# First patches loaded first, merged evictions and a moved norm in the second attention, and an earlier copy of turned rows in layer two

**Profiler page.** The page is one execution under the profiler, slowest core; times in us unless marked ns, Lnnn a source line. Parts: engine busy times, 40 slices in busy tenths (PEclk is TensorE's granted clock), DMA queues, the critical chain, the costliest instruction groups (busy, mean ns, idle before and its releaser), DMA issues. The chain is left out here.

```text
span 1226.2 us, 47279 instructions
## 1 busy us (share of the span) xinstructions
PE 1011.2 (82%) x17232; PEld 899.5 (73%) x17232; DVE 811.1 (66%) x2409; ACT 644.9 (53%) x1721; POOL 586.7 (48%) x780
## 2 busy tenths in 40 slices
PE   2899999984999999998924999999366999999960
PEld 1777777764999988897823787888266888888850
DVE  3788888875777555554524888888486785776543
ACT  2465666654424545554403777767432785666531
POOL 4788888860001466665651333333102455555551
PEclk9999999985999999999966655555555999999995
DMA  5011111104202344456322000000261663552235
GB/s 188 18 43 40 39 39 39 39 14 156 90 25 88 98 110 104 96 120 162 53 41 83 19 27 23 23 23 18 80 227 52 168 161 87 122 121 49 44 51 163
DMA packets 66356, 96.43 MB, mean 79 GB/s; under 512 B 10013, under 2 KB 51071, under 8 KB 65648
## 3 DMA queue, kind: packets, MB, share of 16 engines
q1 hardware_dynamic: 49344, 71.26, 18.2%
q0 software_dynamic: 16896, 23.60, 11.5%
HBM read 68.82 MB, written 29.03 MB: 80 GB/s over the span
## 5 line engine op out<-in xcount | busy, mean ns | idle before, releaser
L859 PE MATMUL m_bank<-m_xt_hl,m_w_hl 128*128 128x128 f16 x4080 | 261.9, 222 | 10.3 <-DVE m_xt_hl L1261 4.6
L859 PEld LDWEIGHTS m_bank<-m_xt_hl,m_w_hl 128*128 128x128 f16 x4080 | 241.1, 99 | 22.7 <-issue 17.5
L1051 POOL DMA_INDIRECT sum<-m_y,m_y_rows x86 | 141.0, 1639 | 165.4 <-DMA sum<-m_y,m_y_rows 100.2
L869 PE MATMUL m_bank<-m_w_hl,m_hid_hl 128*128 128x256 f16 x1740 | 207.3, 273 | 3.6 <-DVE m_y L1253 1.6
L869 PEld LDWEIGHTS m_bank<-m_w_hl,m_hid_hl 128*128 128x128 f16 x1740 | 166.4, 98 | 21.9 <-issue 1.8
L1235 DVE TENSOR_TENSOR m_hid_hl<-m_hidden,m_hid_hl 128x256 f16<-128x256 f32 x290 | 120.2, 423 | 67.5 <-ACT m_hid_hl L971 64.2
L965 ACT ACTIVATE m_hidden<-m_bank,m_b 128x128 f32<-128x128 f32 x328 | 100.2, 365 | 63.7 <-PE m_bank L859 61.3
L1220 DVE TENSOR_TENSOR m_hidden<-m_bank,m_gate 128x256 f32<-128x256 f32 x126 | 52.9, 422 | 98.7 <-ACT m_gate L958 98.0
L971 ACT ACTIVATE m_hid_hl<-m_hidden 128x256 f16<-128x256 f32 x208 | 86.5, 418 | 48.4 <-PE m_bank L869 34.2
L1037 POOL DMA_INDIRECT m_x<-x_split,m_idx x88 | 92.3, 1049 | 35.1 <-PE m_bank L850 17.8
L1037 POOL DMA_INDIRECT m_x<-x_split,plan_index x6 | 6.5, 1081 | 164.4 <-DVE plan_index L1204 152.0
(11 more groups left out here) (269 smaller groups left out, 2292.9 us busy)
## 6 DMA issues: line engine op xcount, KB each, us to landing
plan_w_stage<-experts SPq DMA_DIRECT2D x56, 256.0 KB, 5.2
plan_w_stage<-experts SPq DMA_DIRECT2D x32, 384.0 KB
a_x_in<-patches SPq DMA_DIRECT2D x32, 216.0 KB
x<-a_h SPq DMA_DIRECT2D x128, 37.0 KB
m_rows_in<-x SPq DMA_DIRECT2D x6, 640.0 KB, 6.7
x_split<-m_rows_split SPq DMA_DIRECT2D x6, 640.0 KB
sum<-x SPq DMA_DIRECT2D x1, 2496.0 KB
sum<-m_rows_in SPq DMA_DIRECT2D x19, 128.0 KB
```

The lines of the kernel that those rows point to most:

```text
L859: ins = nc.tensor.matmul(psH[k % NB][:, z, mm], up_w(b, a, z, c, 2 * k + mm), xt[:, r, c], start=i == 0, stop=i == 3 * DC - 1)
L869: ins = nc.tensor.matmul(psY, hid_hl[:, a, m], down_w(b, z, m), start=m == 0 and (a, z) == (0, 0), stop=m == HC - 1 and a == 1)
L1051: nc.gpsimd.indirect_dma_start(out=acc_rows, out_offset=bass.IndirectOffsetOnAxis(ap=y_rows[:, b:b + 1], axis=0), in_=y[:, b], in_offset=N ...
```

**Starting point.**

| what | us |
|---|---|
| median of three runs | 1231.71 |
| the profiled execution's own time | 1227.93 |
| its span | 1226.2 |
| TensorE matmuls, busy | 1011.2 (82%) |
| VectorE, busy | 811.1 (66%) |
| ScalarE, busy | 644.9 (53%) |
| GpSimd, busy | 586.7 (48%) |

**Task.**

```
c_q  = h @ W_DQ  + b_DQ        # 32 features
c_kv = h @ W_DKV + b_DKV       # 32 features
k_r  = h @ W_KR  + b_KR        # 32 features, shared by the heads
q    = [c_q @ W_UQ + b_UQ, c_q @ W_QR + b_QR]     # per head, 128 + 32
k    = [c_kv @ W_UK + b_UK, k_r]
v    = c_kv @ W_UV + b_UV
out  = softmax(q @ k.T / sqrt(160)) @ v @ W_O + b_O
h3   = layernorm(h + out)
```

**Patch.** The patches of the first pair are loaded ahead of all weights, and the loads for later stages move to the seventh step of the first attention. In the second expert layer the copy of the next tile's turned rows out of PSUM moves from the middle of VectorE's loop over parts to its start. In the second attention the keys, query latents and values of a pair, which had three tiles and three copies on each engine, become one tile (cat_hl) with one copy of high parts and one of low parts; their bias comes from one more matmul, and the products that read them take 128 rows, where the joined query weights have 97 columns and zeros elsewhere. The two context copies become one on each engine, and their bias is folded into the output bias. The addition of the norm's epsilon and the multiplication of the probabilities by their inverse sums move from VectorE to GpSimd, and one power serves both norms of a step. The shift of each norm is still taken on VectorE. Clearing of the input tile comes first, and the loads wait for it alone.

```diff
         def _(sp):
+            def load_pair(p, b4):
+                sp.dma_start(x_in[:, b4], io["patches"][bass.ds(p, 1)].rearrange("a k c n -> k (a c) n")).then_inc(S(f"x_in{b4}"), 16)
+
+            load_pair(0, 0)
...
             def step(st):
+                if isinstance(st.h, int) and (st.h, st.u) == (1, 2):
+                    later.load(sp, S("later_in"))
+                    plan.load(sp, S("later_in"))
+                    sp.dma_start(x1[TOKENS:ROWS, :], io["zero_rows"]).then_inc(S("dummy_out"), 16)
...
-                    sp.dma_start(x_in[:, b4], io["patches"][bass.ds(p, 1)].rearrange("a k c n -> k (a c) n")).then_inc(S(f"x_in{b4}"), 16)
+                    if not isinstance(p, int) or p > 0:
+                        load_pair(p, b4)
...
-                    if k == PARTS // 2 and not gated:
+                    if k == 0 and not gated:
                         turned(T + 1)
                     if k == PARTS - 1 and not start:
...
-        w_cat_hl = sb("w_cat_hl", [128, 2, DC, CAT], F16)
-        m_hl = sb("m_hl", [TOP + DL + 1, 2, NH, QK], F16)
...
+        w_cat_hl = sb("w_cat_hl", [128, 2, DC, 128], F16)
+        m_hl = sb("m_hl", [128, 2, NH, QK], F16)
...
+        b_cat_hl = sb("b_cat_hl", [LOW_ROW + 1, 128], F16)
...
+        stats = sb("stats", [128, 2, 6])
...
+        moments = sb("moments", [128, 2, 2, 2])
+        var_eps = sb("var_eps", [128, 2])
+        rstd = sb("rstd", [128, 2, 2])
+        shift = sb("shift", [128, 2, 2])
...
-        k_hl = sb("k_hl", [QK, 4, 2, PAIR], F16)
-        c_hl = sb("c_hl", [TOP + DL + 1, 2, 2, PAIR], F16)
-        v_hl = sb("v_hl", [128, 4, 2, DL], F16)
+        cat_hl = sb("cat_hl", [128, 4, 2, PAIR + DL], F16)
...
         psCV = ps("psCV", [128, PAIR + DL])
-        psC = psCV[0:CAT, 0:PAIR]
+        psC = psCV[:, 0:PAIR]
         psV = psCV[:, PAIR:]
         psO = ps("psO", [128, 512])
         psQ = [ps("psQ0", [QK, 2, NH // 2, SEQ]), ps("psQ1", [QK, 2, NH // 2, SEQ])]
         psS = ps("psS", [128, 512])
         scored = psS[0:TRIO, 0:6 * SEQ].rearrange("r (n k) -> r n k", n=6)
         psT = ps("psT", [128, 2, 3, 112], F16)
-        psM = ps("psM", [128, 512])
-
-        psA = [t[:, 0:DC * SEQ].rearrange("p (c q) -> p c q", c=DC) for t in (psM[:], psX[:].rearrange("p c n -> p (c n)"))]
+
+        psA = psMX[:, :, 0:DC * SEQ].rearrange("p i (c q) -> p i c q", c=DC)
...
+
+        def both(st, skew):
+
+            now = st.active(skew), st.active(skew + 6)
+            p, b, _, _ = st.item(skew if now[0] else skew + 6)
...
-            sp.wait_ge(S("zeroed"), 5)
+            sp.wait_ge(S("x_zeroed"), 1)
...
-            pe.wait_ge(S("zeroed"), 5)
+            pe.wait_ge(S("w_ready"), 4)
+            pe.wait_ge(S("bias_ready"), 4)
+            pe.wait_ge(S("zeroed"), 4)
...
                 by_image = lambda a, c: ht_hl[:, b, a, c].rearrange("p (i q) -> p i q", i=2)[:, :, 0:SEQ]
-                products(psC.rearrange("p (i q) -> p i q", i=2), lambda a, c: w_cat_hl[:, a, c], by_image, DC)
+                nc.tensor.matmul(psC, b_cat_hl[:], ones[:], start=True, stop=False)
+                products(psC.rearrange("p (i q) -> p i q", i=2), lambda a, c: w_cat_hl[:, a, c], by_image, DC, first=False)
                 products(psV, lambda a, c: ht_hl[:, b, a, c], lambda a, c: w_cat_hl[:, a, c, 0:DL], DC).then_inc(S("latent"), 1)
...
-                    ins = products(psQ[h // 4][:, :, h % 4], lambda a, c: m_hl[TOP:TOP + DL + 1, a, h],
-                                   lambda a, c: c_hl[TOP:TOP + DL + 1, b, a].rearrange("r (i q) -> r i q", i=2), 1)
+                    ins = products(psQ[h // 4][:, :, h % 4], lambda a, c: m_hl[:, a, h],
+                                   lambda a, c: cat_hl[:, b4, a, 0:PAIR].rearrange("r (i q) -> r i q", i=2), 1)
...
                     for i in range(2):
                         ins = products(psS[:, (2 * t + i) * SEQ:(2 * t + i + 1) * SEQ], lambda a, c: q_wide[:, b, a, i, at:at + 128],
-                                       lambda a, c: k_hl[:, b4, a, i * SEQ:(i + 1) * SEQ], 1)
+                                       lambda a, c: cat_hl[:, b4, a, i * SEQ:(i + 1) * SEQ], 1)
...
                         for n, (a, z) in enumerate(((0, 0), (0, 1), (1, 0))):
-                            ins = nc.tensor.matmul(psA[i][32 * j:32 * j + 32, c], v_hl[rows, b4, z], pt_hl[rows, a, h],
+                            ins = nc.tensor.matmul(psA[32 * j:32 * j + 32, i, c], cat_hl[rows, b4, z, PAIR:], pt_hl[rows, a, h],
                                                    start=n == 0, stop=n == 2)
-                    ins.then_inc(S("mixed"), 1)
...
                     wait(act, S("projected"), p)
-                    for i in range(2):
-                        act.wait_ge(S("mixed"), 2 * p + 1 + i)
-                        nc.scalar.activation(ctx_hl[:, 0, :, i, 0:SEQ], psA[i], ACT.Identity, bias=b_kv_ws[:, 0:1]).then_inc(S("ctx_high"), 1)
+                    act.wait_ge(S("mixed"), p + 1)
+                    nc.scalar.activation(ctx_hl[:, 0, :, :, 0:SEQ].rearrange("p c i q -> p i c q"), psA, ACT.Copy).then_inc(S("ctx_high"), 1)
                 if st.active(4):
                     p, b, _, b4 = st.item(4)
                     act.wait_ge(S("latent"), p + 1)
                     wait(act, S("scored"), p - 3)
-                    wait(act, S("q"), 2 * (p - 1))
-                    wait(act, S("mixed"), 2 * (p - 3))
-                    nc.scalar.activation(k_hl[0:TOP, b4, 0], psC[0:TOP], ACT.Identity, bias=b_cat_ws[0:TOP, 0:1])
-                    nc.scalar.activation(c_hl[TOP:CAT, b, 0], psC[TOP:CAT], ACT.Identity, bias=b_cat_ws[TOP:CAT, 0:1])
-                    nc.scalar.activation(v_hl[:, b4, 0], psV, ACT.Copy).then_inc(S("latent_high"), 1)
+                    wait(act, S("mixed"), p - 3)
+                    nc.scalar.activation(cat_hl[:, b4, 0], psCV[:], ACT.Copy).then_inc(S("latent_high"), 1)
...
-            pool.wait_ge(S("zeroed"), 5)
+            nc.gpsimd.memset(x[:], 0.0).then_inc(S("x_zeroed"), 1)
+            for t in (m_hl, p_hl, ctx_hl, q_wide):
+                nc.gpsimd.memset(t[:], 0.0).then_inc(S("zeroed"), 1)
+            nc.gpsimd.memset(half_power[:], -0.5).then_inc(S("powers"), 1)
+            nc.gpsimd.memset(eps[:], EPS).then_inc(S("powers"), 1)
+            pool.wait_ge(S("zeroed"), 4)
+            pool.wait_ge(S("powers"), 2)
 
             def step(st):
...
+                        pool.wait_ge(S("w_ready"), 4)
                     nc.gpsimd.tensor_tensor(h2_bias[:, b4], h2[:, b4], out_bias[:], ALU.add).then_inc(S("h2_bias"), 1)
-                if st.active(7):
-                    p, b, _, _ = st.item(7)
-                    pool.wait_ge(S("var_eps2"), p + 1)
-                    wait(pool, S("h3"), p)
-                    nc.gpsimd.tensor_tensor(rstd2[:], var_eps2[:], half_power[:], ALU.pow).then_inc(S("rstd2"), 1)
-                if st.active(1):
-                    p, b, _, b4 = st.item(1)
-                    pool.wait_ge(S("var_eps"), p + 1)
-                    wait(pool, S("h2"), p)
-                    nc.gpsimd.tensor_tensor(rstd[:], var_eps[:], half_power[:], ALU.pow).then_inc(S("rstd"), 1)
+                if st.active(5):
+                    p, b, _, _ = st.item(5)
+                    flat = prob[:, b].rearrange("r t i k -> r (t i) k")
+                    pool.wait_ge(S("row_inv"), p + 1)
+                    nc.gpsimd.tensor_tensor(flat, flat, row_inv[:].unsqueeze(2).broadcast_to([TRIO, 6, SEQ]), ALU.mult).then_inc(S("prob"), 1)
+                some, which, b, n = both(st, 1)
+                if some:
+                    if st.active(7):
+                        p, _, _, _ = st.item(7)
+                        wait(pool, S("h3"), p - 1)
+                        pool.wait_ge(S("moments2"), p + 1)
+                    if st.active(1):
+                        p, _, _, _ = st.item(1)
+                        wait(pool, S("h2"), p - 1)
+                        pool.wait_ge(S("moments"), p + 1)
+                    nc.gpsimd.tensor_tensor(var_eps[:, which], moments[:, b, which, 1], eps[:, which], ALU.add).then_inc(S("var_eps"), 1)
+                    pool.wait_ge(S("var_eps"), n + 1)
+                    nc.gpsimd.tensor_tensor(rstd[:, b, which], var_eps[:, which], half_power[:, which], ALU.pow).then_inc(S("rstd"), 1)
                 if st.active(5):
...
-                    for i in range(2):
-                        dve.wait_ge(S("ctx_high"), 2 * p + 1 + i)
-                        nc.vector.scalar_tensor_tensor(ctx_hl[:, 1, :, i, 0:SEQ], psA[i], b_kv_ws[:, 0:1], ctx_hl[:, 0, :, i, 0:SEQ],
-                                                       ALU.add, ALU.subtract).then_inc(S("ctx_low"), 1)
+                    dve.wait_ge(S("ctx_high"), p + 1)
+                    nc.vector.tensor_tensor(ctx_hl[:, 1, :, :, 0:SEQ].rearrange("p c i q -> p i c q"), psA,
```

(111 more changed lines are left out.)

52 lines of the change are left out of this document (24 added, 28 removed).

**Effect.** New time over old: 0.9724, so faster.

The kernel after takes 1198.87 us (four runs, 1195.59 to 1201.14) against 1232.08 us before: a ratio of 0.9724, 95% interval 0.9696 to 0.9752, or about 33 us less. The profiled execution has a span of 1193.8 us.

| stretch | before, us | after, us | difference |
|---|---|---|---|
| start to the first expert layer's first instruction | 288.4 | 284.3 | -4.1 |
| first expert layer (code unchanged) | 348.7 | 352.1 | +3.4 |
| second attention | 244.3 | 225.5 | -18.8 |
| of that, to the residual sum of the first pair | 42.0 | 34.7 | -7.3 |
| mean step from pair to pair (31 steps) | 6.23 | 5.85 | -0.38 |

The account below looks back on a forecast made before the run. VectorE was taken to set the second attention's pace, TensorE close behind and deciding after the change. From 1231.7 us, 38 for the loop and 8 for the two starts gave about 1186; the forecast was 1187 us, range 1165 to 1224.

Parts of the forecast that it names:

- The earlier turned rows are worth about nothing: Second expert layer: copying the next tile's turned rows earlier in VectorE's loop over parts was given about no gain.
- VectorE loses 1.3 us a pair: Second attention: multiplication (0.36 us), epsilon additions (0.29) and merged evictions (0.7) leave VectorE, from 5.2 to 3.9 us a pair.
- If the clock stays at 0.50, the pair stays near 6.2 us: Second attention: TensorE decides; at the lower clock no gain a pair; a rise for most of the stage was held likelier.
- The wider query loads: Second attention: query weights growing from 65 to 97 columns make 24 loads cost up to 0.6 us more at clock 0.50.
- A pair then takes about 5.1 us, 32 times 1.2: Second attention's loop: with the clock at its upper level for most of the stage, 32 pairs gain 1.2 us each, 38 us.
- The start, 5 us: Kernel start: patches loaded first are ready before the weights, VectorE's setup ends at about 19.5 us, and 5 us are gained.
- Clearing the input first, 3 us: Start of the second attention: clearing the input first gains an estimated 3 us.

**Why the prediction was right in its direction and wrong in two of its steps.**

The prediction said 1187 us, range 1165 to 1224, from a gain of 38 us in the second attention's loop, 5 at the start, 3 at the second attention's start, and nothing from the earlier copy of turned rows. Measured were 1198.87 us against 1232.08, a ratio of 0.9724 (0.9696 to 0.9752). In the profiled executions the loop gave 11.8 us, the start 4.1, the second attention's start 7.3, and the second expert layer, where the copy is, 12.8. That the time came within 12 us of the forecast was luck: a missed gain made up for half of the 26 us by which the loop fell short. Without it the kernel would have taken about 1212 us, still inside the range.

**The main causes.** The gain comes in the main from two stages. In the second expert layer, the earlier copy of the turned rows alone brought the kernel to a ratio of 0.9899, about 12.5 us; the layer went from 327.8 to 315.0 us with the whole change. In the second attention, less work on VectorE, together with a higher granted clock, brought the stage from 244.3 to 225.5 us. With the query products back on 33 rows, and so a lower clock, the stage took 233.2 and 232.1 us in two runs: some 7 of the 18.8 us hang on the 128 rows. How the rest divides among the merged evictions, the work moved to GpSimd and the earlier clearing, no run shows. The middle of the loop gained almost nothing, 6.48 us a pair before and 6.37 after, as its transfers held it there. Some 4 us more came at the start of the kernel.

**The earlier turned rows are worth about nothing: this step failed.** The page before showed only 4.6 us of TensorE's waits under this copy's name, and 17.5 us of its weight loads' waits under "issue", time in which the engine waits for nothing that the profile shows:

```profile
L859 PE MATMUL m_bank<-m_xt_hl,m_w_hl 128*128 128x128 f16 x4080 | 261.9, 222 | 10.3 <-DVE m_xt_hl L1261 4.6
L859 PEld LDWEIGHTS m_bank<-m_xt_hl,m_w_hl 128*128 128x128 f16 x4080 | 241.1, 99 | 22.7 <-issue 17.5
```

The prediction gave no reason for its nothing. The copy stood on VectorE behind subtractions that wait for ScalarE, and the weight loads for the next tile need it: they waited 12.7 us in 180 us under "issue", about 0.4 us in each of 30 tiles. With the copy at the loop's start that wait is 0.6 us, and a tile takes 5.57 us in place of 5.93: 41 steps of 0.36 us are 15 us, of which the end of the stage gives some back. With the copy moved and nothing else changed, a tile took 5.63 us and no such wait was left.

**VectorE loses 1.3 us a pair: the direction was right, the size a little off.** VectorE was busy 156.64 of 192 us at 6.23 us a pair before, and 125.44 of 178 at 5.85 after, 5.1 and 4.1 us a pair. That TensorE did not set the pace before is shown by the kernel before with its products padded to 128 rows: the clock rose from 0.53 to 0.76 over 740 to 800 us, TensorE's busy time fell from 54.37 to 46.00 of 60 us, and the time stayed (ratio 0.9987, 0.9968 to 1.0006). That the transfers did not is shown by splitting them there, which left the pair at 6.24 us. VectorE with its handshakes is what remains; no run took both away at once.

**If the clock stays at 0.50, the pair stays near 6.2 us, but it likely rises as the matmuls go to 128 rows: right.** Both cases were seen. With the query products on 33 rows, two pairs at a clock of 0.50 to 0.52 took 6.40 us with TensorE busy throughout. The wider query loads were part of it: 97 columns came 85 ns apart there (4.1 us for 48 loads), against 65 ns for the 65 columns before; 24 of them cost 0.5 us, where up to 0.6 was predicted. At 0.82 the pair took 5.10 us. The kernel after has 0.80 over the stage, and its query loads come 63 ns apart (28.8 us for 456). The rows are shown to go with the clock by the kernel before padded to 128 rows, above.

**A pair then takes about 5.1 us, 32 times 1.2: this step failed, and it is where the rest of the expected gain went.** The first pairs did run at 5.14 and 5.13 us. But each pair has four transfers of 37 rows of 1 KB, and they drained no faster than 6.37 to 6.39 us a pair. The queue's issues, 0.3 us each at first, grew to 1.3 to 1.6 us, VectorE began to wait for the loads (17.0 us in 120), and the loop ran at the queue's pace; the mean over all pairs was 5.85. With each transfer issued as 32 and 5 rows, and nothing else changed, the pair took 5.16 us on average and 5.33 in the middle of the loop, the stage 200.4 us and the kernel 1171.45 us (ratio 0.9511, 0.9466 to 0.9557). The same split in the kernel before left its pair at 6.24 us, so this limit was met only because the engines became faster; but it lay just 0.1 us under the 6.48 us of the old loop's middle, so that a lighter step of the engines could gain no more there. The prediction has no term for the queue. The windows that it read show a share of 0.07 of the DMA engines' time. Over 740 to 800 us it is 6.8% of 16 engines, before as after, and that is 1.09 engines: about what one engine without a pause would show. The Trainium skill, "DMA: Bandwidth & Descriptors", section "Why a DMA increments its semaphore by 16 and not by 1", says that a transfer is spread over the largest number of engines up to 16 that divides the slowest dimension of both its sides; for 37 rows that is 1. The trace agrees, with the 1.09 engines and with the gain from 32-row parts.

Two rivals were tried and fell as what held the loop at 6.37 us. The wait of TensorE for the low part of the turned tokens (21.8 us in 120) vanished when that subtraction was put back early, and came back ahead of the scores, with the pair at 5.86 us. The wait of ScalarE for the probabilities from GpSimd outlived the split transfers at about half its size (10.3 us in 100, from 22.2 in 120) while the pair fell to 5.16.

**The start, 5 us: right in size.** The first embedding product began at 16.6 us in place of 22.4, but VectorE's setup, pushed back by the patches ahead of the weights, ended at 20.7 us, not at the predicted 19.5, so 4.1 us were left in this pair of executions. Over the profiled executions of all kernels here the first expert layer begins at 284.7 us on average with the new start (six) and at 289.5 with the old (four), 4.8 us apart. **Clearing the input first, 3 us: right, sized a little low.** The loads were issued 1.4 us after the start of the second attention in place of 5.9, and the first statistics came after 12.0 us in place of 16.2, 4.2 us sooner. The first pair's residual sum came 7.3 us sooner; where the other 3.1 us come from is not shown. Neither start was changed alone in a run, so these two causes are read from the traces.

**What to carry to other kernels.**

Before a loop is predicted to run faster, its queue is to be priced like an engine: transfers per step times their drain time, by the rows each one carries and not by the share of all 16 engines. Here that price was 6.37 us for a pair that took 6.48. A wait that a page files under "issue" can be on the critical path of every tile (0.4 of 5.93 us here); the order of waits on the engine that does the copy shows it. And limits that lie close together (here VectorE's work, TensorE at the lower clock and the queue) pay only when all are moved: in the kernel before, the higher clock alone gave nothing, and the split transfers alone left the pair as it was. A mean over a loop also hides where it gained: read its middle apart from its first and last steps.

**What the runs showed of the hardware.**

A store or load of 37 rows of 1 KB drained in about 1.6 us (four in 6.39 us), and a pair of issues that took 0.6 us at first took 2.7 to 3.2 us once transfers had piled up: a long issue on the queue was the sign that it was the limit. Splitting them in 32 and 5 rows doubled their number and ended the limit: the middle of the loop went from 6.37 to 5.33 us a pair.

The same zeros added to the operands, with the same number of columns streamed, went with a granted clock of 0.76 in place of 0.53 in one kernel, and 0.76 in place of 0.61 in the other, over the same 60 us.

Loads of 128 weight columns came closer together than those of 96: in the kernel before, over 720 to 840 us, 91 ns apart for 96 columns (10.2 us for 112) beside 54 ns for 128 (6.1 us for 114); in the kernel after with 33 rows, at a clock of 0.50 to 0.52, 67 ns for 128 (0.8 us for 12) beside 85 ns for 97. The Trainium skill, "TensorE: Matmul & The Clock Gate", section "Weight-path perf modes — Fast Weight Load (FWL) and DoubleRow", says that a faster weight load is on when there are 128 weights and they are not FP32; the trace agrees in the direction.
